# Post-layernorm two-layer block on 8 cores: one dequantized chunk added later, gates turned sooner, and eight products on zeros instead of six

**Trace summary.** One profiled execution on the slowest core, in us unless ns is written; L12 is line 12 of the kernel. 1 busy time (PEld: TensorE's weight loads), 2 busy tenths in 40 slices (PEclk: granted clock), 3 DMA queues, 4 the chain that ended last, 5 costly groups with the idle time before them and its releaser, 6 DMA issues.

```text
span 97.7 us, 1923 instructions; the slowest of 8 cores (93.6 to 97.7 us)
## 1 busy us (share of the span) xinstructions
PE 85.4 (87%) x503; PEld 70.2 (72%) x503; DVE 50.3 (51%) x133; ACT 29.0 (30%) x70; POOL 22.0 (22%) x41
## 2 busy tenths in 40 slices
PE   3929989579999999999999999899998999999600
PEld 1308859457868787789888868799997887788400
DVE  0002388778729660300963200696116668589971
ACT  3100540003543132062303536132447025480000
POOL 5200000405799700006080200034200020000040
PEclk9995799985999999999999999999999999999997
DMA  0969999994030832000241442000000000000003
GB/s 22 242 127 233 384 325 325 329 271 159 0 107 8 247 82 95 7 0 9 101 107 17 112 108 92 0 0 3 0 0 7 0 0 0 0 0 7 3 0 107
DMA packets 3345, 8.89 MB, mean 91 GB/s; under 512 B 429, under 2 KB 839, under 8 KB 2951
## 3 DMA queue, kind: packets, MB, share of 16 engines
q1 hardware_dynamic: 3191, 8.69, 31.0%
q10 hardware_dynamic: 144, 0.08, 0.3%
HBM read 8.50 MB, written 0.26 MB: 90 GB/s over the span
## 4 chain that ended last, share of the span: by engine, by line
PE 70%; DVE 10%; issue 7%; DMA 6%; ACT 2%; DVEq 1%; POOLq 1%; POOL 1%; SPq 0%; ACTq 0%
PE D L895 14%; PE U L884 12%; DMA x<-d_x 6%; PE M L884 5%; PE U L1105 4%; PE M L940 4%; PE T L807 3%; PE D L1019 3%; PE M L997 3%; PE M L846 2%; PE T L1019 2%; PE U L1019 2%; PE M L819 2%; PE M L948 2%; PE D L1105 2%
## 5 line engine op out<-in xcount | busy, mean ns | idle before, releaser
L409 POOL TENSOR_TENSOR rstd<-mv,mhalf 128x1 f32<-128x1 f32 (+1 forms) x11 | 7.3, 664 | 57.9 <-DVE mv L619 57.7
L895 PE MATMUL D<-dn_w,r 128*128 128x256 f32 x64 | 15.9, 380 | 0.3 <-ACT r L487 0.3
L895 PEld LDWEIGHTS D<-dn_w,r 128*128 128x128 f32 x64 | 11.8, 190 | 2.1 <-issue 0.7
L884 PE MATMUL U<-x1T,up_w 128*128 128x256 f32 x44 | 12.5, 418 | 0.7 <-DVE x1T L560 0.7
L884 PEld LDWEIGHTS U<-x1T,up_w 128*128 128x128 f32 x44 | 8.6, 203 | 2.8 <-issue 1.5
L487 ACT ACTIVATE r<-U,cols 128x256 f32<-128x256 f32 x11 | 5.2, 474 | 11.2 <-PE U L884 11.2
L587 DVE SCALAR_TENSOR_TENSOR stage<-stage 128x512 f32<-128x512 int32 x8 | 7.2, 904 | 0.0
L884 PE MATMUL M<-x1T,up_w 128*128 128x256 f32 x20 | 5.8, 419 | 0.0
L807 PE MATMUL T<-cols,x 128*128 128x128 f32 x24 | 4.3, 285 | 1.0 <-DVE x L625 1.0
L884 PEld LDWEIGHTS M<-x1T,up_w 128*128 128x128 f32 x20 | 4.2, 219 | 0.8 <-issue 0.2
L819 PE MATMUL M<-x 128*128 128x256 f32 x8 | 2.9, 496 | 2.0 <-DMA x<-d_x 1.9
(11 more groups left out here) (180 smaller groups left out, 170.8 us busy)
## 6 DMA issues: line engine op xcount, KB each, us to landing
stage<-d_q SPq DMA_DIRECT2D x3, 1024.0 KB, 12.8
mup<-d_moe_up SPq DMA_DIRECT2D x5, 256.0 KB, 2.8
mdn<-d_moe_dn SPq DMA_DIRECT2D x5, 256.0 KB, 2.7
stage<-d_q SPq DMA_DIRECT2D x2, 512.0 KB, 7.1
l<-d_l SPq DMA_DIRECT2D x1, 520.0 KB, 16.9
x<-d_x SPq DMA_DIRECT2D x2, 256.0 KB, 4.4
late<-d_lora SPq DMA_DIRECT2D x4, 64.0 KB, 5.0
rows<-d_rows SPq DMA_DIRECT2D x1, 256.0 KB, 17.4
```

What stands on the lines that cost most here:

```text
L409: g.tensor_tensor(rstd[n][:, at], mv[n][:, at, 1], mhalf[:, 0:at.stop - at.start], ALU.pow).then_inc(ln_r[n], 1)
L884: op = mm(u_bank(n), up_w[:, t, k * P:(k + 1) * P], x1T[:, t, half(h)], start=t == 0, stop=t == DT - 1, skip_group_check=True)
L895: return mm(presum(2, 2 * h + c), rbuf[n % RING][:, tok(c)], dn_w[:, k, :], start=k == 0 and (c == 0 or h == 1), stop=k == HT - 1, skip_gr ...
```

**Old kernel.**

| | us |
|---|---|
| median of 3 runs | 99.1 (98.69 to 108.64) |
| profiled execution | 99.24 |
| its span, slowest core (core 4) | 97.7 |
| spans of cores 0 to 7 | 97.5, 95.1, 95.2, 97.5, 97.7, 93.6, 95.2, 97.0 |
| PE busy in it | 85.4 (87%) |
| DVE busy | 50.3 (51%) |

**Reference program.**

```python
energy = einsum('bci,bcj->bij', x, x)                  # 256 x 256 for each batch
x = LN(x + einsum('bcj,bij->bci', x, softmax(energy)))
# 4-bit FFN: w = (q - 7.5) * scale, with a low-rank part on both weights
x = LN(x + relu(x @ w_up + b_up + x @ A_u @ B_u) @ w_down + b_down + ...)
# shift by half the length, LN, key and value, a scan over time, output
x = LN(x + W_output(scan(exp(-u * sigmoid(k)) * v)))
# top 2 of 8 experts, and a shared one of twice the width, exact gelu
x = LN(x + sum_e gate_e * (gelu(x @ w1_e + b1_e) @ w2_e + b2_e) + shared(x))
```

**Modification.** Three edits of the step lists. The products on zeros ahead of the energy become eight (512 columns each). `add.1` goes from behind `deq.1` to behind `ln_apply.1.1`. `gT` goes ahead of `shared.1` on PE and behind `gelu.3` on ACT, and `gbias` ahead of `eprod.2`. On ACT `gT` thus comes one gelu later, on PE four instructions sooner.

```diff
@@ "pe"
-    warm.6 energy.0 energy.1 energy.2 energy.3 energy_own.0 ...
+    warm.8 energy.0 energy.1 energy.2 energy.3 energy_own.0 ...
...
-    ... rbc4 h.1.4 hS.6.4.9.5.7 shared.0 shared.1 gT eprod.2 gbias eprod.3 eprod.4 eprod.5 eprod.6 eprod.7 eprod.8 eprod.9
+    ... rbc4 h.1.4 hS.6.4.9.5.7 shared.0 gT shared.1 gbias eprod.2 eprod.3 eprod.4 eprod.5 eprod.6 eprod.7 eprod.8 eprod.9
@@ "act"
-    states_up rbc4 gating gelu.0 gelu.1 gelu.2 gT gelu.3 gelu.4 gelu.5 gelu.6 gelu.7 gelu.8 gelu.9
+    states_up rbc4 gating gelu.0 gelu.1 gelu.2 gelu.3 gT gelu.4 gelu.5 gelu.6 gelu.7 gelu.8 gelu.9
@@ "dve"
-    mirror softmax.0 softmax.1 soft_scale.0 xT.1 soft_scale.1 xT.3 deq.0 add.0 deq.1 add.1
-    ln_sum.1.0 ln_aggr.1.0 ln_sum.1.1 ln_aggr.1.1 ln_apply.1.0 ln_apply.1.1 x1T.1 deq.2 add.2
+    mirror softmax.0 softmax.1 soft_scale.0 xT.1 soft_scale.1 xT.3 deq.0 add.0 deq.1
+    ln_sum.1.0 ln_aggr.1.0 ln_sum.1.1 ln_aggr.1.1 ln_apply.1.0 ln_apply.1.1 add.1 x1T.1 deq.2 add.2
```

More of the change, by code:

```diff
@@ L42 @@
     "pe": """
-    warm.6 energy.0 energy.1 energy.2 energy.3 energy_own.0 energy_own.1 energy_own.2 energy_own.3 mirror xT.0 xT.1 lora.0.1.2.3 xT.2 xT.3
+    warm.8 energy.0 energy.1 energy.2 energy.3 energy_own.0 energy_own.1 energy_own.2 energy_own.3 mirror xT.0 xT.1 lora.0.1.2.3 xT.2 xT.3
     PT.0 PT.1 attn.0.0 attn.1.0 attn.0.1 attn.1.1 attn.2.0 attn.2.1 attn.3.0 attn.3.1
@@ L49 @@
     h.0.0 y2T.2 y2T.3 h.0.1 shift.3 shift.2 h.0.2 y3T.3 y3T.2 h.0.3 kv.1 x2T.3 h.0.4 rbc.1 h.1.0 logits h.1.1 h.1.2
-    outp.0 outp.1 hS.0.2.1.3.8 logitsS h.1.3 rbc4 h.1.4 hS.6.4.9.5.7 shared.0 shared.1 gT eprod.2 gbias eprod.3 eprod.4 eprod.5 eprod.6 eprod.7 eprod.8 eprod.9
+    outp.0 outp.1 hS.0.2.1.3.8 logitsS h.1.3 rbc4 h.1.4 hS.6.4.9.5.7 shared.0 gT shared.1 gbias eprod.2 eprod.3 eprod.4 eprod.5 eprod.6 eprod.7 eprod.8 eprod.9
     """,
```

**Effect.** Slower: a run takes 8.6% more time than it did.

The changed kernel took 106.9 us (median of six runs, 106.32 to 107.48); the kernel before, run in turn with it, took 98.7 to 99.1 us three times and 106.8 to 108.6 three times. The ratio is 1.086, with an interval of 1.077 to 1.096. These two groups of times are two levels of the granted clock, and they are the subject of this study: in the long executions the two cores of one pair or more (0 and 1, 2 and 3, 4 and 5, 6 and 7) hold a clock of 0.81 of the full one for most of the time, and the slowest core is one of them. The ratio compares the long executions of the changed kernel with the short ones of before. Long beside long, 106.3 to 107.5 us against 106.8 to 108.6, the changed kernel is not slower; what changed is how often the long time is paid, six times of six against three of six.

A forecast was written before the change was run, and what follows sets the result against it. The prediction took PE to bound the kernel from the first up product on. Its terms, 0.6 + 1.0 + 0.5 + 0.3 = 2.4 us saved, gave 96.7 us, range 94.6 to 98.4.

The forecast's parts named there:

- The add: Second chunk's add on DVE, moved behind the first layernorm's normalising steps: layernorm about 0.75 us sooner, counted as 0.6 us.
- The zeros: Two more products on zeros ahead of the energy: its instructions run at a higher clock, 1.0 us on the slowest core.
- The half clock at the first up products: First feed-forward layer's start: with less PE idle time before it, some cores keep their clock, counted as 0.5 us.
- The gates: Tail: the gates' copy on ACT moves up by 0.9 us, but expert products on PE set the end, 0.3 us.
- The sum: Whole kernel: 0.6 + 1.0 + 0.5 + 0.3 = 2.4 us gained, so 96.7 us.
- The step that failed: Whole kernel: a time slower by 2% would need a new wait, and none was seen; slower had chance 0.04.

**Why the prediction was wrong.**

The prediction was 96.7 us, in a range of 94.6 to 98.4. Measured were 106.9 us, beside 98.7 to 99.1 us in three executions of the kernel before and 106.8 to 108.6 in three. The main cause: the change took away the stretch at half clock that most cores had at their first up products, and with it some of PE's idle time (0.99 us in place of 1.72 between the first attention product and the first up product). The cores that kept the full clock from there came out 2.3 us faster. But in every one of eight executions one to three pairs of cores (0 and 1, 2 and 3, 4 and 5, 6 and 7) were granted only 0.81 of the clock; in the traced one that began at 23 us and held to the end. Such a core took 104.6 us instead of 93.4, and the slowest core sets the time: 106.9 us. The kernel before pays the same price, but not always: in 13 of 33 executions.

Point by point:

- **The add**, forecast at 0.6 us for an earlier start of the up products. Right, and a little small: from the first attention product to the first up product the time fell from 6.35 to 5.61 us, 0.74.
- **The zeros**, forecast at 1.0 us by a higher clock for the energy. Right for the zeros by themselves: the sixteen energy instructions of one core went from 5.66 to 3.95 us, and with the eight products on zeros alone the cores outside 0.81 took 94.6 us in place of 95.7, 1.1 less. But on top of the other edits they gave only 0.2: with the whole change and six products on zeros these cores took 93.7 us, with eight 93.5, a difference no larger than that of the kernel before between chips (95.7 to 95.9).
- **The half clock at the first up products**, forecast at 0.5 us. It vanished from all eight cores of the profiled execution, where six had it before (3.24 to 1.97 us for the first eight instructions on one core). The term was too small: the moved add alone, which also removed this stretch, brought 1.9 us (95.7 to 93.8) where 0.6 and 0.5 were forecast for the two together.
- **The gates**, forecast at 0.3 us. Wrong: at most 0.1 us. The gates' copy came 0.87 us sooner, but the last scaling stood 13.02 us behind the first product of the shared expert before and after, and PE was busy for 9.74 of the ten us from that product on (9.75 before): the expert products set the end. With the two early edits alone the undisturbed cores took 93.6 us, against 93.5.
- **The sum.** 2.4 us was forecast, and the cores at the full clock gained 2.3 on average (95.8 to 93.5 us; the profiled executions give 96.1 and 93.4). That the total fits is in part luck: the half clock was worth more than forecast, and the zeros and the gates on top of it less.
- **The step that failed** is the one that said a time slower by 2% would need a new wait, and that none is in sight. There is no new wait: on a core at 0.81 PE was busy for 65.26 of the 65.50 us from 24.5 us on, and each product took longer, eight down products 2.27 us in place of 1.89. The prediction put this level at nothing: it counted every gain of clock as free. The kernel before already had an execution at 108.64 us beside 98.69: that spread, 10% of the time, stood beside its median and went unread. It was the price of the other level, on show ahead of the change.

What shows that the clock is the cause. Each early edit alone, the eight products on zeros or the moved add, raised the share of pairs at 0.81 from 2 of 36 (the kernel before on that chip) to 8 of 20 and 12 of 24. Both edits together, with the gates left as before, had 16 of 24, and took 106.4 to 107.8 us in all six executions. And no work had to be moved to get it: the kernel before, with PE's idle time around the first layernorm filled by seven products on zeros, was long (106.8 to 109.1 us) in five of six executions, against three of eleven without them. And in the eleven traced executions of this study 12 pairs had a core at half clock between 16 and 28 us, and none of them got 0.81; of the 32 pairs without it 15 did (four of these already ahead of 16 us). Three of these executions had pairs of both kinds and pairs at 0.81: there 0 of 4 pairs with the half clock got it, and 7 of 8 without (three of the seven ahead of 16 us). In 27 executions of the kernel before, 86 pairs that stayed above 0.9 had a core with a mean clock below 0.98, the mark of a stretch at half clock wherever it lies, and 10 had none; 12 were at 0.81, and 10 of these had means of 0.846 to 0.852 on both cores, the values of pairs whose traces show the full clock up to 21.5 us or later (0.841 to 0.854). That is about even chances for a pair without half clock, and hardly any for a pair with it. The association is strong; that the fall itself protects a pair rests on two comparisons, the filled gaps (7 of 24 against 5 of 44) and a pause of PE that was idle or filled with zeros (of the pairs not already at 0.81 ahead of it, by their mean clocks, 1 of 16 against 4 of 11), and each is weak by itself.

What fell on the way. That the two added products on zeros are the trigger: the change without them was long in four of six executions. That the early start of the up products is: with 3.4 us of products on zeros ahead of them, so that they started 2.6 us later, 9 pairs of 16 were at 0.81. That an idle pause in that place cures it: 5 pairs of 20 still were, four of them by their mean clocks from ahead of the pause, and where none was the time was 100.8 and 101.9 us, above the 99 of the kernel before.

The Trainium skill, page "TensorE: Matmul & The Clock Gate", Part 1, names the level: a peak-current limiter takes the clock to 13/16 (1.95 GHz) once three cores of a die run dense matmuls, and holds it while the load lasts. The value agrees with the granted 0.81 of the traces, and so does the holding, in all but one traced pair, whose clock was back at 1.00 from 78 us on. The scope differs: the page has the whole die, while here it came to one pair while the other pair of the same die stayed at 0.98 to 0.99 (cores 2 and 3 at 0.849 and 0.848, cores 0 and 1 at 0.994 and 0.984). By the records here the pair is the unit: in 84 executions 120 pairs were at 0.81, and in none of them one core alone. From the page's 13/16 the price of the level could have been estimated: every product behind that point stretched by 16/13, or 1.23; eight down products measured 1.20. But the rule holds for the kernel before as well, which was long in 13 of 33 executions only, so that it is the change that loses does not come out of it.

What stays open: why one pair is taken and another, in the same condition, is not; why on one chip the two early edits together had 16 pairs in 24, and the whole change with the copy of one turned tile 0.7 us later 20 in 28, where the filled gaps had 7 in 24 (the change's up products start more in step on all cores, between 17.1 and 18.3 us, before between 17.8 and 20.5, but that was not tried by itself); and whether the data of the products matter. With all weights of the first feed-forward layer zero, 7 of 16 pairs were at 0.81, but by their mean clocks (0.811 to 0.831) all seven from ahead of that layer. None of the eight pairs that came to it at the full clock got 0.81 there, where 10 of 26 did in the changed kernel. That points to the data, and is too little to settle it.

**What to carry to other kernels.**

Read the spread of the times and the clock of every core before the chain of waits: a kernel with times of 99 and 108 us has two prices, and a change is worth the shift in how often each is paid as well as the shift of each. On all eight cores, PE work that becomes denser on every core at once may cost the slowest core more than it gains the others, and the comparison needs many executions on the same chip: three of the kernel before would not have given its rate. Report such a change by both numbers, here 2.3 us gained per undisturbed core and 11.2 us lost on a limited one.

**What the runs showed of the hardware.**

- The granted clock has a level of 0.81 beside the full and the half one. It comes to both cores of a pair, in the traced execution of the change at 23.0 and 23.2 us, never to one core alone (120 pairs in 84 executions), and 0 to 4 pairs of one execution have it. Eight down instructions took 2.27 us there and 1.89 at the full clock, a ratio of 1.20.
- It began at 21.5 to 26 us on eleven traced pairs, at 10 to 12 us on three (two with zero weights) and between 4 and 7 us on one. The mean clock of a core tells which: 0.841 to 0.854 for the eleven, 0.822 to 0.831 for the three.
- In one traced execution, of the change with the copy of one turned tile 0.7 us later, a pair got it by 7 us and was back at 1.00 from 78 us on. That pair's spans were 104.0 and 103.5 us.
- The recorded clock and the pace of the products differ at the start: core 0 of the kernel before has a granted clock of 1.00 between 5.1 and 10 us in its windows, and so has core 5, while eight energy instructions took 3.75 us on the one and 2.33 on the other. At the very start the record alone is not to be trusted; the prediction read the half clock there from the pace.
- Chips may differ: the kernel before had pairs at 0.81 in 2 of 9, 5 of 7 and 3 of 11 executions on three chips, counts that are small for a firm difference.
